# Moving the transposes of the probabilities behind the output projection, and splitting their copies between ScalarE and VectorE

## The chip, the cores and the metric

The kernel runs on one core of one Trainium2 chip. The metric is the device time of one execution in microseconds; lower is better. Engines are called by the profile's names: PE is TensorE (PEld its weight loads), DVE is VectorE, ACT is ScalarE, POOL is GpSimd, SP is SyncE. Each engine runs its own instructions in order; semaphores hold it where it needs another engine's result.

## The reference, cut to what matters

Batch 8, 512 tokens, width 512, context of 77 tokens with 384 features, 16 heads of 64. Everything is float32.

```python
def xattn(x, context, mask, g_norm, null_kv, Wq, Wkv, Wout, g_out):
    q = layer_norm(x, g_norm) @ Wq                       # [8, 512, 1024]
    k, v = split(context @ Wkv, 2)                       # [8, 77, 1024] each
    k, v = with null_kv as one more key and value        # 78 keys
    sim = (q * s) @ (k * s)^T per head, masked           # s = 64 ** -0.25
    out = (softmax(sim) @ v) @ Wout
    return layer_norm(out, g_out)
x = x + tanh(g_xattn) * xattn(layernorm(x), ctx, ...)
x = x + tanh(g_ffn) * (layernorm(x) @ W[idx] + b[idx])   # one of 8 experts, picked by argmax
```

## The kernel before, in words

**Units and slots.** The work of the eight batches is cut into units of two heads each (128 of the 1024 inner columns): 8 units a batch, 64 in all. The main part of the program is a row of 64 slots, `slot(b, u)` with b = 0..7 and u = 0..7, followed by three short drain slots. Batches 0, 1 and 7 are written out, batches 2 to 6 are a loop. All engines walk through the same slots. The large products (query and output projections, the expert) are done as three passes on split operands (`three`, lines 503 to 505: hi by hi, lo by hi, hi by lo).

**The software pipeline.** In slot g = 8b + u, PE does in this order: the query projection of unit g (12 matmuls into the bank `WORK`); 16 transposes of the probabilities of unit g-2 (`turn_prob`, line 576: half of them into bank `TURN`, half into the next); in slots that have it, the expert's product of one 128-token tile of the batch before (`feed_forward`, 12 matmuls); the output projection of unit g-3 (`project`, 12 matmuls over four 128-token tiles, into banks 0 to 3); the scores of unit g (`scores`, line 567, into banks `SCORE` and `WORK`); the products of the turned probabilities of unit g-2 with the values (`weigh_values`, line 610); and a transpose of a token tile, of the next batch's x in u = 0..3 (line 509) or of the normalised middle result in u = 4..7 (`turn_z`, line 582).

**ACT in a slot:** exp of unit g-1, the copy of the queries out of PSUM, the two copies of the turned probabilities into `p_t` (line 839, one for each of the two banks), in u = 2 four copies `y_out` of the finished output projection, in u = 4..7 the normalisation `zn` (line 818) of one token tile, the copy `o_hi` of the attended values (line 848), and a copy of the turned tile.

**DVE in a slot:** statistics of token tiles (x in u = 0, 1; y in u = 2, 3), the sum and the reciprocal of the softmax of unit g-1, in u = 4..7 a chain over one token tile of the batch before (`row`, `z_stat`, `z_mv`, `z_var`, `z_nmr`, with POOL's power `z_rstd` in its middle), the expert's result where there is one, then `unmask` (line 1062, two additions that read the scores of unit g), the row maximum `s_top`, and the remainders `o_lo` and of the turned tile.

**POOL** subtracts the maximum from the scores, raises variances to the power -1/2, multiplies the exponentials by the reciprocal sums, and adds the bias.

**Slots without an expert product.** `feed_forward` stands in u = 5, 6, 7 and in u = 0 of the next batch; not in u = 1 to 4, not in batch 0, and in batch 7 not in u = 7. So the slots that have DVE's z chain but no expert product are u = 4 of batches 1 to 7, and u = 7 of batch 7: eight.

**Waits around the change.** `weigh_values` waits for both copies of `p_t` (semaphore `s_pt`). The transposes wait for the probabilities (`s_prob`), for the remainder `o_lo` of the unit before, whose bank they overwrite, and for the bank of the last turned tile (`cross_free`); these three waits stand ahead of the last three matmuls of the query projection.

Of the kernel before, what the change touches and what calls it, by code (L numbers as in the profile page):

```python
# [27 lines left out]
ACT = mybir.ActivationFunctionType  # L28
AX = mybir.AxisListType

P = 128
EPS = 1e-5
MASKED = 3.0e38
DH = 64


def flamingo_program(nc, x, ctx_t, mask, g_xattn, g_ffn, g_norm, null_kv, w_q, w_kv, w_out, g_out,
                     ffn_w, ffn_b, ffn_logits, ffn_u, out):
    B, N, D = x.shape
    C, BJ = ctx_t.shape  # L40
    J = BJ // B
    JN = J + 1
# [20 lines left out]
    def sem(name):  # L63
        return stack.enter_context(nc.semaphore(name))
# [5 lines left out]
    with stack:  # L70
# [122 lines left out]
        s_q = sem("s_q")  # L193
        s_exp = sem("s_exp")
        s_pt = sem("s_pt")
        s_o_hi = sem("s_o_hi")
        s_xt_hi = sem("s_xt_hi")
        s_y = sem("s_y")
# [84 lines left out]
        def prob_bank(b, u, e):  # L283

            return SCORE + e if last_unit(b, u, 2) else TURN + e

        def value_bank(b, u):

# [209 lines left out]
        def _(pe):  # L498
# [98 lines left out]
            def weigh_values(b, u):  # L597

                g = b * NU + u
                vu = (u - 2) % NU  # L600
                when(pe, s_pt, 2 * (g - 1))
                if vu % HALF == 0:

                    vb = b if u >= 2 else b - 1
                    when(pe, s_v_in[vu // HALF], 16 * (vb + 1))
                    if isinstance(b, int) and b == 0:
                        pe.wait_ge(s_null_v, 16)
                for e in range(2):
                    cols = slice(vu * P + e * DH, vu * P + (e + 1) * DH)
                    mm = pe.matmul(ps[DH * e:DH * (e + 1), value_bank(b, u), :], v_sb[:, cols], p_t[:, e, :],  # L610
                                   start=True, stop=True)
                mm.then_inc(s_pv_mm, 1)
# [29 lines left out]
            def slot(b, u):  # L642
# [6 lines left out]
                if not (isinstance(b, int) and g == 0):  # L649
# [2 lines left out]
                cols = slice(u * P, (u + 1) * P)  # L652
                three(ps[:, WORK, :], [(wq_hi[:, c, cols], wq_lo[:, c, cols], xt_hi[:, par, c, :], xt_lo[:, par, c, :])
                                       for c in range(DC - 1)], True, False)
                if pv:
                    when(pe, s_prob, g - 1)
                    when(pe, s_o_lo, g - 2)
                    cross_free(b, u)
                three(ps[:, WORK, :], [(wq_hi[:, c, cols], wq_lo[:, c, cols], xt_hi[:, par, c, :], xt_lo[:, par, c, :])
                                       for c in range(DC - 1, DC)], False, True).then_inc(s_q_mm, 1)  # L660
                late = V_LATE.get(u, ()) if isinstance(b, int) and b == 0 else ()
# [3 lines left out]
                        pe.wait_ge(s_v_dve, 2 + u // 2)  # L665
                    values(late[0], (late[0] - 4) % 4)
                if pv:
                    for i in range(2 * TT):
                        turn_prob(b, u, i)
                when(pe, s_masked, 2 * g)  # L670
                if ff:
                    if u == HALF + 1 and not (isinstance(b, int) and b > 1):
# [12 lines left out]
                    when(pe, s_res, TT * (ff[0] - 1) + ff[1] + 1)  # L685
                if yv:
                    project(b, u, [TT - 1])
                else:
                    pe.matmul(ps[:, SCORE, 0:N], xt_hi[:, 1, 0, 0:P], xt_hi[:, 1, 0, :], start=True, stop=True)
                scores(u)  # L690
# [50 lines left out]
        def _(act):  # L741
# [91 lines left out]
            def prob_out(b, u):  # L833

                g = b * NU + u
                when(act, s_pv_mm, g - 2)
                for e in range(2):
                    when(act, s_pt_mm, 2 * (g - 2) + e + 1)
                    act.activation(p_t.rearrange("j e (t r n) -> j r (e t) n", r=2, n=DH)[:, e],  # L839
                                   ps[0:JN, prob_bank(b, u, e), :].rearrange("j (i n) -> j i n", n=DH),  # L840
                                   ACT.Copy).then_inc(s_pt, 1)

            def attended_hi(b, u):
                g = b * NU + u
# [4 lines left out]

            def slot(b, u):  # L850
                _, nxt, prev = has(b)
                g = b * NU + u
                sv, _ = unit_back(b, u, 1)
                pv, _ = unit_back(b, u, 2)
                xt, zt, ff = x_tile(b, u), z_tile(b, u), ff_tile(b, u)
                if sv:
                    exponential(b, u)
                when(act, s_s_mm, g)
                when(act, s_q_mm, g + 1)
                act.activation(q_sb[:], ps[:, WORK, :], ACT.Copy).then_inc(s_q, 1)  # L860
                if isinstance(b, int) and b == 0 and u in V_LATE:
                    values_left(V_LATE[u][0], (V_LATE[u][0] - 4) % 4)
                if pv:
                    prob_out(b, u)
                if prev and u == 2:
                    when(act, s_res_in, 16 * b)
                    for t in range(TT):
                        y_out(b, t)
                if zt is not None:
                    norm_z(b, zt)  # L870
                if pv:
                    attended_hi(b, u)
                if xt is not None:
                    x_hi(b + 1, xt, CROSS)
                if zt is not None:
                    z_hi(b, zt, CROSS)
                for n in splits_in(b, u):
                    if n == W_O + 2:
                        act.wait_ge(s_v_mm, 2 * VT)
                    split_hi(n)  # L880
# [20 lines left out]
        def _(dve):  # L901
# [164 lines left out]
            def total(b, u):  # L1066
# [4 lines left out]
                when(dve, s_prob, g - 1)  # L1071
                dve.reciprocal(s_rcp[:], s_sum[:]).then_inc(s_rcp_ok, 1)  # L1072

            def attended_lo(b, u):
                when(dve, s_o_hi, b * NU + u - 1)
                hi, lo = output_of(b, u, 2)
# [3 lines left out]
            def slot(b, u):  # L1080
# [27 lines left out]
                    dve.wait_ge(s_mask, 1)  # L1108
                if prev and u == 2:
                    y_stats(b, [0, 1])  # L1110
                when(dve, s_pt_mm, 2 * (g - 1))
                unmask(b, u, 1)
                unmask(b, u, 0)
                when(dve, s_masked, 2 * g + 2)
# [12 lines left out]
            def drain(u):  # L1127
                g = B * NU + u
                if unit_back(B, u, 1)[0]:
# [5 lines left out]
                    dve.tensor_tensor(prob[:, (u - 1) % 2, :, :], prob[:, (u - 1) % 2, :, :], spread(s_rcp[:]),  # L1135
                                      ALU.mult).then_inc(s_prob, 1)
                if unit_back(B, u, 2)[0]:
                    attended_lo(B, u)

            run(dve, slot, drain)  # L1140
# [166 lines left out]
```

## Time and profile before

| | us |
|---|---|
| median of 3 runs (707.16 to 708.53) | 707.92 |
| the profiled execution | 706.78 |
| its span | 704.9 |
| PE busy in the span | 691.3 (98%) |
| DVE busy | 484.4 (69%) |
| ACT busy | 297.8 (42%) |
| POOL busy | 249.1 (35%) |
| mean granted clock of TensorE, share of full speed | 0.997 |

The span runs from the first to the last instruction of the profiled execution; 1.9 us of its time lie outside. PE is busy nearly all the time, so the question is always what stands between two of its matmuls. A busy time in a row of one instruction runs from its start to its end; the next matmul starts before the end of the one ahead of it, so the pace is the distance from start to start.

### The profile page before, as it was taken

How to read it: one execution, taken by the hardware profiler on the slowest of the kernel's cores; microseconds unless marked ns; L12 is line 12 of the kernel's file. 1: busy time of each engine (PE TensorE's matmuls, PEld its weight loads, DVE VectorE, ACT ScalarE, POOL GpSimd, SP SyncE). 2: the span in 40 equal slices, each digit the busy share in tenths (PEclk: the TensorE clock that was granted, in tenths of full speed). 3: DMA queues.
4: the chain of work that ended last, by engine and by line, in shares of the span. 5: the costliest groups of instructions: out<-in, count | busy, mean ns of one | idle time of the engine just before them, and what ended most of it. 6: DMA issues, size and time to landing. Idle time of an engine off the chain costs nothing.

```text
span 704.9 us, 14880 instructions
## 1 busy us (share of the span) xinstructions
PE 691.3 (98%) x5753; PEld 499.8 (71%) x5753; DVE 484.4 (69%) x923; ACT 297.8 (42%) x491; POOL 249.1 (35%) x247
## 2 busy tenths in 40 slices
PE   8999999999999999999999999999999999999796
PEld 7977767677767777777767777777767777667565
DVE  5946757686667866687667766686767774586765
ACT  7534454543354424543345433543435342542421
POOL 2112424343333343244432443344433432244213
PEclk9999999999999999999999999999999999999999
DMA  7963322110231003100131003100120003000101
GB/s 236 333 221 103 110 87 69 56 25 10 70 101 40 10 1 128 54 24 9 54 113 39 9 0 128 54 24 9 54 83 9 9 0 129 11 1 30 61 15 75
DMA packets 29260, 45.69 MB, mean 65 GB/s; under 512 B 10642, under 2 KB 10658, under 8 KB 29226
## 3 DMA queue, kind: packets, MB, share of 16 engines
q1 hardware_dynamic: 28933, 44.87, 19.6%
q0 software_dynamic: 288, 0.35, 0.2%
q8 instruction: 24, 0.39, 0.2%
q14 instruction: 11, 0.08, 0.0%
q10 hardware_dynamic: 4, 0.00, 0.0%
HBM read 31.77 MB, written 13.43 MB: 64 GB/s over the span
## 4 chain that ended last, share of the span: by engine, by line
PE 94%; DVE 3%; ACT 1%; issue 1%; POOL 0%; DMA 0%; ACTq 0%; DVEq 0%
PE ps L503 24%; PE ps L505 22%; PE ps L504 22%; PE ps L610 9%; PE ps L567 6%; PE ps L576 5%; PE ps L509 3%; PE ps L582 2%; DVE row L1024 1%; DVE z_stat L1029 0%; DVE row L1017 0%; DVE y_stat L1146 0%; DMA route<-in_L_ffn_u 0%; DVE prob L1062 0%; ACT zn L818 0%
## 5 line engine op out<-in xcount | busy, mean ns | idle before, releaser
L1239 POOL TENSOR_TENSOR prob<-prob,s_top 128x624 f32<-128x624 f32 x63 | 77.8, 1234 | 181.0 <-DVE s_top L1115 181.0
L1062 DVE TENSOR_TENSOR prob<-ps,mask_bias 128x312 f32<-128x312 f32 x128 | 55.8, 478 | 116.1 <-PE ps L567 115.4
L848 ACT ACTIVATE o_hi<-ps 128x512 fp32r<-128x512 f32 x64 | 38.3, 598 | 188.1 <-PE ps L610 188.1
L503 PE MATMUL ps<-wo_hi,o_hi 128*128 128x512 f32 x256 | 105.3, 412 | 0.9 <-DVE o_lo L1077 0.9
L503 PE MATMUL ps<-xt_hi,wq_hi 128*128 (+1 forms) x256 | 105.6, 413 | 0.1
L505 PE MATMUL ps<-wo_lo,o_hi 128*128 128x512 f32 x256 | 101.3, 396 | 0.0
L504 PE MATMUL ps<-wo_hi,o_lo 128*128 128x512 f32 x256 | 101.1, 395 | 0.0
L505 PE MATMUL ps<-xt_lo,wq_hi 128*128 (+1 forms) x256 | 100.1, 391 | 0.0
L504 PE MATMUL ps<-xt_hi,wq_lo 128*128 (+1 forms) x256 | 100.1, 391 | 0.0
L1250 POOL TENSOR_TENSOR prob<-prob,s_rcp 128x624 f32<-128x624 f32 x63 | 81.8, 1298 | 34.6 <-DVE s_rcp L1072 34.6
L831 ACT ACTIVATE prob<-prob 128x624 f32<-128x624 f32 x64 | 46.5, 727 | 62.4 <-POOL prob L1239 60.8
L610 PE MATMUL ps<-p_t,v_sb 78*64 78x512 f32 x256 | 69.8, 624 | 1.2 <-ACT p_t L839 1.2
L839 ACT ACTIVATE p_t<-ps 78x512 f32<-78x512 f32 x128 | 69.1, 590 | 3.2 <-PE ps L576 3.2
L1069 DVE TENSOR_REDUCE s_sum<-prob 128x8 f32<-128x624 f32 x64 | 51.3, 801 | 21.7 <-ACT prob L831 21.4
L818 ACT ACTIVATE zn<-row,z_nmr,z_rstd 128x512 f32<-128x512 f32 x32 | 26.0, 816 | 90.3 <-DVE z_nmr L1046 90.3
L503 PEld LDWEIGHTS ps<-wo_hi,o_hi 128*128 128x128 f32 x256 | 48.2, 188 | 16.0 <-issue 1.5
L503 PEld LDWEIGHTS ps<-xt_hi,wq_hi 128*128 128x128 f32 x256 | 48.1, 188 | 14.6 <-issue 3.3
L505 PEld LDWEIGHTS ps<-wo_lo,o_hi 128*128 128x128 f32 x256 | 48.3, 189 | 11.4
L1204 POOL TENSOR_TENSOR z_rstd<-z_var,half_neg 128x1 f32<-128x1 f32 x32 | 17.6, 550 | 109.0 <-DVE z_var L1037 109.0
L567 PEld LDWEIGHTS ps<-k_sb,q_sb 64*64 64x64 f32 x2048 | 39.2, 133 | 23.1 <-issue 23.1
L505 PEld LDWEIGHTS ps<-xt_lo,wq_hi 128*128 128x128 f32 x256 | 48.1, 188 | 10.5
L504 PEld LDWEIGHTS ps<-wo_hi,o_lo 128*128 128x128 f32 x256 | 48.4, 189 | 9.3
(115 smaller groups left out, 1212.3 us busy)
## 6 DMA issues: line engine op xcount, KB each, us to landing
xin<-in_x SPq DMA_DIRECT2D x32, 256.0 KB, 2.9
x_res<-in_x SPq DMA_DIRECT2D x8, 1024.0 KB, 5.4
out<-row SPq DMA_DIRECT2D x30, 256.0 KB, 2.4
stage<-in_L_xattn_Wkv SPq DMA_DIRECT2D x6, 512.0 KB, 5.7
k_dram<-k_st SPq DMA_DIRECT2D x8, 308.0 KB, 5.4
k_sb<-k_dram SPq DMA_DIRECT2D x16, 154.0 KB, 2.6
v_sb<-v_dram SPq DMA_DIRECT2D x16, 154.0 KB
stage<-in_L_xattn_Wq SPq DMA_DIRECT2D x4, 512.0 KB, 6.3
```

Source lines behind the costliest of these rows:

```text
L503: pe.matmul(out_ap, a_hi, b_hi, start=(first and n == 0), stop=False)
L504: pe.matmul(out_ap, a_lo, b_hi, start=False, stop=False)
L505: mm = pe.matmul(out_ap, a_hi, b_lo, start=False, stop=(last and n == len(terms) - 1))
L567: mm = pe.matmul(ps[DH * c:DH * (c + 1), SCORE + e, t * JN:(t + 1) * JN], q_sb[rows, t * P + DH * c:t * P + DH * (c + 1)], k_sb[rows, u, : ...
L610: mm = pe.matmul(ps[DH * e:DH * (e + 1), value_bank(b, u), :], v_sb[:, cols], p_t[:, e, :], start=True, stop=True)
L831: act.activation(prob[:, i, :, :], prob[:, i, :, :], ACT.Exp).then_inc(s_exp, 1)
L839: act.activation(p_t.rearrange("j e (t r n) -> j r (e t) n", r=2, n=DH)[:, e], ps[0:JN, prob_bank(b, u, e), :].rearrange("j (i n) -> j i n ...
L848: act.activation(output_of(b, u, 2)[0], ps[:, value_bank(b, u), :], ACT.Copy).then_inc(s_o_hi, 1)
L1062: dve.tensor_tensor(prob[:, u % 2, TT * e:TT * (e + 1), :], psum_scores(e), mask_bias[:, bass.ds(b, 1), :].to_broadcast([P, TT, JN]), ALU. ...
L1069: dve.tensor_reduce(s_sum[:], prob[:, (u - 1) % 2, :, :], AX.X, ALU.add).then_inc(s_sum_ok, 1)
L1239: pool.tensor_tensor(prob[:, i, :, :], prob[:, i, :, :], spread(s_top[:]), ALU.subtract)\
L1250: pool.tensor_tensor(prob[:, i, :, :], prob[:, i, :, :], spread(s_rcp[:]), ALU.mult)\
```

## The change

The 16 transposes move from behind the query projection to behind the last tile of the output projection, directly ahead of the scores. The three waits of the transposes move to behind the query projection. ACT now copies one of the two banks only; DVE copies the other (`prob_out` on DVE, a `tensor_copy`, new semaphore `s_pt_dve`), ahead of `unmask`. `weigh_values` waits for both semaphores. In u = 2 ACT does three of the four `y_out` ahead of its copy and one behind. In the drain slots DVE's copy stands ahead of `attended_lo`, and in the first of them behind the softmax's last steps of unit 63, which DVE does there.

```diff
@@ PE, weigh_values
-                when(pe, s_pt, 2 * (g - 1))
+                when(pe, s_pt, g - 1)
+                when(pe, s_pt_dve, g - 1)
@@ PE, slot
                 three(ps[:, WORK, :], [... for c in range(DC - 1)], True, False)
-                if pv:
-                    when(pe, s_prob, g - 1)
-                    when(pe, s_o_lo, g - 2)
-                    cross_free(b, u)
                 three(ps[:, WORK, :], [... for c in range(DC - 1, DC)], False, True).then_inc(s_q_mm, 1)
...
                 if pv:
-                    for i in range(2 * TT):
-                        turn_prob(b, u, i)
+                    when(pe, s_prob, g - 1)
+                    when(pe, s_o_lo, g - 2)
+                    cross_free(b, u)
                 when(pe, s_masked, 2 * g)
...
                 if yv:
                     project(b, u, [TT - 1])
+                    for i in range(2 * TT):
+                        turn_prob(b, u, i)
+                elif pv:
+                    pe.matmul(ps[:, SCORE, 0:N], xt_hi[:, 1, 0, 0:P], xt_hi[:, 1, 0, :], start=True, stop=True)
+                    for i in range(2 * TT):
+                        turn_prob(b, u, i)
                 else:
                     pe.matmul(ps[:, SCORE, 0:N], xt_hi[:, 1, 0, 0:P], xt_hi[:, 1, 0, :], start=True, stop=True)
                 scores(u)
@@ ACT, prob_out
-                for e in range(2):
-                    when(act, s_pt_mm, 2 * (g - 2) + e + 1)
-                    act.activation(p_t.rearrange(...)[:, e], ps[0:JN, prob_bank(b, u, e), :].rearrange(...), ACT.Copy).then_inc(s_pt, 1)
+                when(act, s_pt_mm, 2 * (g - 2) + 1)
+                act.activation(turned(0), ps[0:JN, prob_bank(b, u, 0), :].rearrange("j (i n) -> j i n", n=DH),
+                               ACT.Copy).then_inc(s_pt, 1)
@@ ACT, slot
+                if prev and u == 2:
+                    when(act, s_res_in, 16 * b)
+                    for t in range(TT - 1):
+                        y_out(b, t)
                 if pv:
                     prob_out(b, u)
                 if prev and u == 2:
-                    when(act, s_res_in, 16 * b)
-                    for t in range(TT):
-                        y_out(b, t)
+                    y_out(b, TT - 1)
@@ DVE
+            def prob_out(b, u):
+                g = b * NU + u
+                when(dve, s_pv_mm, g - 2)
+                when(dve, s_pt_mm, 2 * (g - 1))
+                dve.tensor_copy(turned(1), ps[0:JN, prob_bank(b, u, 1), :].rearrange("j (i n) -> j i n", n=DH))\
+                    .then_inc(s_pt_dve, 1)
@@ DVE, slot
                 if prev and u == 2:
                     y_stats(b, [0, 1])
-                when(dve, s_pt_mm, 2 * (g - 1))
+                if pv:
+                    prob_out(b, u)
                 unmask(b, u, 1)
                 unmask(b, u, 0)
@@ DVE, drain
                 if unit_back(B, u, 2)[0]:
+                    prob_out(B, u)
                     attended_lo(B, u)
```

Two places of the program in which the order changes. First PE in the loop's slot u = 4, before, from the end of the query projection (`xt_lo,wq_hi`) to the tile transpose; `ident,prob` are the transposes of the probabilities, `wo` the output projection.

```order
L505 MATMUL ps<-xt_lo,wq_hi 128x512
L576 MATMUL ps<-ident,prob 78x64 x16
L503 MATMUL ps<-wo_hi,o_hi 128x512
L504 MATMUL ps<-wo_hi,o_lo 128x512
L505 MATMUL ps<-wo_lo,o_hi 128x512
...
L567 MATMUL ps<-k_sb,q_sb 64x78 x16
L610 MATMUL ps<-p_t,v_sb 64x512 x2
L582 MATMUL ps<-ident,zn 128x128 x4
```

The same place of PE, now (line numbers are the changed kernel's, five to six higher).

```order
L510 MATMUL ps<-xt_lo,wq_hi 128x512
L508 MATMUL ps<-wo_hi,o_hi 128x512
L509 MATMUL ps<-wo_hi,o_lo 128x512
...
L510 MATMUL ps<-wo_lo,o_hi 128x512
L581 MATMUL ps<-ident,prob 78x64 x16
L572 MATMUL ps<-k_sb,q_sb 64x78 x16
L616 MATMUL ps<-p_t,v_sb 64x512 x2
L587 MATMUL ps<-ident,zn 128x128 x4
```

The transposes have gone from between query and output projection to the scores, and only the scores stand between them and the products with the values that read their copies.

Then DVE in the loop's slot u = 4, before, from the softmax's sum to the reading of the scores; `z_nmr` is the last link of the z chain.

```order
L1069 TENSOR_REDUCE s_sum<-prob 128x8
L1072 RECIPROCAL s_rcp<-s_sum 128x8
L1024 SCALAR_TENSOR_TENSOR row<-row,y_rstd,x_res 128x512
L1029 BN_STATS z_stat<-row 128x6
L1033 BN_AGGR z_mv<-z_stat 128x2
L1037 TENSOR_SCALAR z_var<-z_mv 128x1
L1046 SCALAR_TENSOR_TENSOR z_nmr<-z_mv,z_rstd 128x1
L307 REGISTER_ALU
L1062 TENSOR_TENSOR prob<-ps,mask_bias 128x312 x2
```

And now.

```order
L1038 BN_STATS z_stat<-row 128x6
L1042 BN_AGGR z_mv<-z_stat 128x2
L1046 TENSOR_SCALAR z_var<-z_mv 128x1
L1055 SCALAR_TENSOR_TENSOR z_nmr<-z_mv,z_rstd 128x1
L1088 COPY p_t<-ps 78x8x64
L312 REGISTER_ALU
L1071 TENSOR_TENSOR prob<-ps,mask_bias 128x312 x2
```

DVE's copy of the turned probabilities has come in behind the whole z chain and ahead of the reading of the scores.

## Rows read from the trace of the kernel before

**Rows 1.** The page: busy time of PE, and the chain that ended last.
```profile
PE 691.3 (98%) x5753; PEld 499.8 (71%) x5753; DVE 484.4 (69%) x923; ACT 297.8 (42%) x491; POOL 249.1 (35%) x247
...
PE 94%; DVE 3%; ACT 1%; issue 1%; POOL 0%; DMA 0%; ACTq 0%; DVEq 0%
```

**Rows 2.** Timeline of PE, slot u = 4, batch 3: start us, duration us, engine, line, operation.
```profile
300.53 1.08 PE L610 MATMUL ps<-p_t,v_sb 78*64 78x512 f32 x4
...
304.56 0.39 PE L505 MATMUL ps<-xt_lo,wq_hi 128*128 x1
304.88 0.65 PE L576 MATMUL ps<-ident,prob 64*78 64x64 f32 x16
305.46 0.50 PE L503 MATMUL ps<-wo_hi,o_hi 128*128 128x512 f32 x1
305.79 0.39 PE L504 MATMUL ps<-wo_hi,o_lo 128*128 128x512 f32 x1
306.02 0.39 PE L505 MATMUL ps<-wo_lo,o_hi 128*128 128x512 f32 x1
...
308.11 0.40 PE L505 MATMUL ps<-wo_lo,o_hi 128*128 128x512 f32 x1
308.44 0.77 PE L567 MATMUL ps<-k_sb,q_sb 64*64 64x78 f32 x32
309.14 1.08 PE L610 MATMUL ps<-p_t,v_sb 78*64 78x512 f32 x4
310.15 0.66 PE L582 MATMUL ps<-ident,zn 128*128 128x128 f32 x4
```

**Rows 3.** Timeline of all engines in the first drain slot.
```profile
664.86 0.64 PE L576 MATMUL ps<-ident,prob 64*78 64x64 f32 x16
665.01 0.81 DVE L1135 TENSOR_TENSOR prob<-prob,s_rcp 128x624 f32<-128x624 f32 x1
665.60 1.08 ACT L839 ACTIVATE p_t<-ps 78x512 f32<-78x512 f32 x2 [1.70 <-PE ps L576]
666.73 1.08 PE L610 MATMUL ps<-p_t,v_sb 78*64 78x512 f32 x4 [1.22 <-ACT p_t L839]
```

**Rows 4.** Groups by line: count, busy us, mean ns of one, idle before.
```profile
L839 ACT ACTIVATE p_t<-ps 78x512 f32<-78x512 f32 x128 | 69.1, 590 | 3.2 <-PE ps L576 3.2
L1115 DVE TENSOR_REDUCE s_top<-prob 128x8 f32<-128x624 f32 x64 | 51.4, 804 | 2.2
L980 DVE TENSOR_SCALAR k_st<-ps 128x308 f32<-128x308 f32 x8 | 3.6, 466 | 0.0
L944 DVE COPY v_st<-ps 128x512 f32<-128x512 f32 (+1 forms) x5 | 3.4, 690 | 1.3 <-PE ps L505 1.1
```

**Rows 5.** Timeline of DVE, ACT and POOL, same stretch as rows 2.
```profile
300.66 0.87 DVE L1062 TENSOR_TENSOR prob<-ps,mask_bias 128x312 f32<-128x312 f32 x2 [1.45 <-PE ps L567]
...
301.71 0.60 ACT L848 ACTIVATE o_hi<-ps 128x512 fp32r<-128x512 f32 x1 [3.68 <-PE ps L610]
...
302.34 0.69 DVE L1077 TENSOR_TENSOR o_lo<-ps,o_hi 128x512 fp32r<-128x512 f32 x1
...
307.94 1.23 POOL L1250 TENSOR_TENSOR prob<-prob,s_rcp 128x624 f32<-128x624 f32 x1
308.01 1.18 DVE L1046 SCALAR_TENSOR_TENSOR z_nmr<-z_mv,z_rstd 128x1 f32<-128x1 f32 x1 [0.66 <-POOL z_rstd L1204]
...
309.23 0.81 ACT L818 ACTIVATE zn<-row,z_nmr,z_rstd 128x512 f32<-128x512 f32 x1 [2.59 <-DVE z_nmr L1046]
309.28 0.87 DVE L1062 TENSOR_TENSOR prob<-ps,mask_bias 128x312 f32<-128x312 f32 x2
```

**Rows 6.** Timeline of DVE: reading of the scores in other slots, idle before in brackets.
```profile
320.66 0.87 DVE L1062 TENSOR_TENSOR prob<-ps,mask_bias 128x312 f32<-128x312 f32 x2 [1.89 <-PE ps L567]
...
372.07 0.87 DVE L1062 TENSOR_TENSOR prob<-ps,mask_bias 128x312 f32<-128x312 f32 x2 [0.79 <-PE ps L567]
...
627.95 0.86 DVE L1062 TENSOR_TENSOR prob<-ps,mask_bias 128x312 f32<-128x312 f32 x2
...
659.52 0.87 DVE L1062 TENSOR_TENSOR prob<-ps,mask_bias 128x312 f32<-128x312 f32 x2
```

More of the change, by code:

```diff
@@ L195, in flamingo_program @@
         s_pt = sem("s_pt")
+        s_pt_dve = sem("s_pt_dve")
         s_o_hi = sem("s_o_hi")
@@ L285, in prob_bank, with turned @@
             return SCORE + e if last_unit(b, u, 2) else TURN + e
+        def turned(r):
+            return p_t.rearrange("j e (t r n) -> j r (e t) n", r=2, n=DH)[:, r]
         def value_bank(b, u):
@@ L836, in prob_out @@
                 when(act, s_pv_mm, g - 2)
-                for e in range(2):
-                    when(act, s_pt_mm, 2 * (g - 2) + e + 1)
-                    act.activation(p_t.rearrange("j e (t r n) -> j r (e t) n", r=2, n=DH)[:, e],
-                                   ps[0:JN, prob_bank(b, u, e), :].rearrange("j (i n) -> j i n", n=DH),
-                                   ACT.Copy).then_inc(s_pt, 1)
+                when(act, s_pt_mm, 2 * (g - 2) + 1)
+                act.activation(turned(0), ps[0:JN, prob_bank(b, u, 0), :].rearrange("j (i n) -> j i n", n=DH),
+                               ACT.Copy).then_inc(s_pt, 1)
             def attended_hi(b, u):
```

## The prediction, made before the changed kernel was run

> **What bounds the kernel now.** I read three views. The page first: the reader is to see that PE is busy 98% of the span and holds 94% of the chain that ended last [rows 1]. So only what stands between two matmuls counts. Second, PE's timeline over one whole slot, for its pace: inside a product the matmuls start 0.23 us apart (305.79, 306.02), but at three seams it is 0.32 to 0.33: query projection to transposes (304.56 to 304.88), first to second matmul behind the transposes (305.46 to 305.79), output projection to scores (308.11 to 308.44) [rows 2]. PE waits for nobody there. Third, the other engines in that same slot, to see how near they are: DVE begins to read the scores at 309.28, with no idle time ahead of it, 0.09 us behind the end of `z_nmr` (308.01 + 1.18 = 309.19) [rows 5]; the scores ended at 308.44 + 0.77 = 309.21 [rows 2]. In this slot DVE is exactly in time and has no reserve. In other slots it has idled 0.79 to 1.89 us before [rows 6].
>
> **The seams on PE.** From the last matmul of the query projection to the products with the values it takes 309.14 - 304.56 = 4.58 us before: 0.32 to the transposes, 0.58 for them, 0.33 to the second matmul of the output projection, 2.32 for its other ten steps, 0.33 to the scores, 0.70 for them [rows 2]. After: the output projection follows at the plain pace, 0.23 + 0.23 + 2.32, then 0.32 to the transposes. Two seams of 0.10 are gone. If the transposes took 0.58 and the scores 0.70 as before, the products with the values would start 2.78 + 0.32 + 1.28 = 4.38 us after that last matmul: 0.20 saved a slot.
>
> **The new wait.** Before, the output projection (2.65 us) lay between the transposes and the products that read their copies. Now only the scores do, and the copies are not covered. The first drain slot shows this sequence bare: transposes start at 664.86, ACT's copy at 665.60, so 0.74 us later, 0.10 behind their end; two copies take 1.08; the products start 0.05 behind their end (665.60 + 1.08 = 666.68 to 666.73) [rows 3]. One copy on ACT is 0.59 [rows 4]. DVE's copy has no row of its own. The nearest is DVE's plain copy of 512 columns out of PSUM, 0.690 us; the bounds are 0.466 for 308 columns out of PSUM and 0.804 for 624 columns read once [rows 4]. I take 0.69, since columns and source are the same; the target's order in pieces of 64 costs ACT nothing visible (0.590 for its copy in such pieces against 0.60 for a plain one) [rows 4, 5]. With 0.06 to 0.10 from the transposes' end (0.65 after their start [rows 2]) to the start of the copy, DVE ends 0.65 + 0.06 + 0.69 = 1.40 after that start, ACT at about 1.32, and the products can start at 1.45. PE could have started them at 1.28. It waits 0.17.
>
> So an ordinary slot takes 2.78 + 0.32 + 1.45 = 4.55 against 4.58. By differences finer than the rows' rounding I would not trust more than -0.02 us a slot. 62 slots of the main part have transposes: 62 x -0.02 = -1.2 us. With the bounds of DVE's copy: at 0.466 ACT's copy is the later one and the products start at 1.32 + 0.05 = 1.37, -0.10 a slot, -6.2 us in all; at 0.804 they start at 1.56, +0.09 a slot, +5.6 us.
>
> The Trainium skill (VectorE: DVE Perf Modes, the section on the TRN2 errata) prices a VectorE copy out of PSUM at 120 cycles plus one per column at 0.96 GHz, an estimate of 0.66 us here. The sum by that price would be 1.9 us lower; the trace's copy of that size took 0.69 us, and that is used.
>
> **The eight slots in which DVE is late.** DVE's copy stands behind the z chain and ahead of reading the scores. Wherever DVE idles ahead of that reading, the copy fits: it must start 0.74 us ahead of the products, about 0.9 us ahead of where the reading starts now, and the smallest idle time is 0.79 in u = 2, where it is made of waiting for ACT's `y_out`, which now comes earlier because the output projection does; 1.89 in u = 5 [rows 6]. In u = 4 there is none [rows 5]. There are eight slots of the kind, with a z chain and no expert product: u = 4 of seven batches and u = 7 of the last; in the last batch both show no idle time either [rows 6].
>
> Their sum, counted from the start of the score reading in u = 3 (300.66): `z_nmr` ends at 309.19 and the next DVE instruction starts at 309.28, 8.62 later [rows 5]. The copy now starts there, ends at 8.62 + 0.69 = 9.31, and the products start at 9.36. Also, in u = 3 the products start 0.13 ahead of the reading now (300.53 and 300.66) [rows 2, 5] and will start 0.03 behind it (1.45 against the scores' end at 1.28 - 0.70 + 0.77 = 1.35 and 0.07 on). So `o_hi`, which follows the products, comes 0.16 later, and `o_lo`, which starts 0.03 behind `o_hi`'s end (301.71 + 0.60, 302.34) [rows 5], with it, and so the rest of DVE's chain. Products to products: 9.36 + 0.16 - 0.03 = 9.49 us, against 309.14 - 300.53 = 8.61 before [rows 2]. That is +0.88, or +0.90 over an ordinary slot after the change. 8 x 0.90 = +7.2 us. Bounds: +0.70 if nothing is passed on by `o_hi`, +1.05 with the slower copy, so +5.6 to +8.4.
>
> Why PE gets none of it back: its work is the same, and it had no idle time to give. What is late next in such a slot is hidden: `zn` on ACT starts at `z_nmr`'s end and takes 0.81, its transpose stands 1.01 behind the products (309.14 to 310.15) [rows 2, 5], which now are later than it needs. In the slot behind, with an expert product, DVE has 1.89 of idle time to take up the delay [rows 6].
>
> **The smaller edits.** The waits moved behind the query projection are for things long done (no idle time ahead of the transposes in rows 2): nothing. The moved `y_out`: its first three follow the tiles of the projection, 0.69 us each against 0.60 for a copy, so ACT is free when the transposes end: nothing; if it were not, the products of seven slots would wait up to 0.6, +4 at most. ACT's halved copying: nothing, ACT is idle before `o_hi` (3.68) [rows 5]. ACT's `zn` now stands behind a copy that comes later: it starts 0.65 + 0.07 + 0.59 = 1.31 after the transposes, ends at 2.12, and is needed at 1.45 + 1.01 = 2.46: nothing. First drain slot: ACT needs one copy, to 666.20, DVE's stands behind its multiplication (ends 665.82) and ends near 666.55, so the products start 0.15 earlier than 666.73 [rows 3]: -0.15.
>
> **The sum.** -1.2 + 7.2 - 0.15 = +5.9 us. The profiled execution took 706.78, its span 704.9 with 1.9 outside; after, 712.7. The median of the runs shown, 707.92, is 1.14 above the profiled one; on it the forecast is 713.8 us, 0.8% slower.
>
> **The rivals.**
>
> *A, the forecast:* 713.8, own range 711 to 717. Chance 0.64.
>
> *B, the seams alone decide.* The copies end ahead of the scores and DVE catches up in u = 4. The seams would give 62 x -0.20 = -12.4, so 695.5. For it: the seams are plain in rows 2. Against: it needs products 1.28 after the transposes start, and the copy on ACT alone, the faster one, gives 1.37 [rows 3, 4]. A half of it (one of the two hidden) gives 701 to 705. Chance of any such case 0.08. The Trainium skill (TensorEngine Tiling (Array Packing), Key Properties) says that changing the tiling mode drains TensorE; by that rule a slot has one change fewer, which is this gain, and the trace agrees with 0.10 us at either side of the transposes.
>
> *C, balance.* DVE's copy is as short as its lower bound (-6.2), and the late slots cost about 8 x 0.72 = 5.8, since the copy in them is shorter too: 707.92 - 0.6, about 707.3, no change. Or the z chain turns out not to hold the copy, which leaves -1.2: 706.7. Against: DVE's order is fixed, the copy is behind `z_nmr`. Chance 0.13.
>
> *D, the copy is slow* on DVE, 0.80, from its target in pieces: +5.6 + 8 x 1.01 - 0.15 = +13.5, so 721.4. It decides from a copy over 0.70 on: every slot pays. Against: ACT does not slow down with the same target. Chance 0.10.
>
> *E, the change does not do what it says:* the transposes are no cheaper next to the scores, since their tile shapes differ (64*78 and 64*64 [rows 2]) and the seam to the output projection comes back at the scores. It changes nothing in A, because the products wait for the copies at 1.45 anyway; with hidden copies (B) it would halve the gain. Chance 0.05, at 712 to 716.
>
> **How the numbers follow.** What a measurement of this kernel can tell from no change is about 0.2%, 1.4 us. Slower (A, D, E): 0.64 + 0.10 + 0.05 = 0.79, of which I give 0.02 to no change; faster: B with 0.08 and 0.02 of C, 0.10; no change: the rest, 0.13. The range 708 to 718 holds A, E and the upper part of C; it leaves out B and D.
>
> **What the changed profile would show.** PE: the first matmul of the output projection 0.23 behind the query projection's last; transposes 0.32 behind the last of the output projection; products with the values 1.45 behind the transposes, with PE idle ahead of them and named to DVE's copy in nearly all 62 slots, about 0.17 each and about 1.0 in eight. DVE: the copy 0.69 long, directly behind `z_nmr` in u = 4; its idle time ahead of the score reading mostly gone. u = 3 to u = 4, products to products, 9.5 us. The forecast is wrong if the products start under 1.35 behind the transposes, or if u = 4 takes less than 9 us.

## The result, and the profile after

The changed kernel takes 721.07 us (median of 4, 720.56 to 721.51), the kernel before beside it 708.22 (median of 4): ratio 1.0181, 95% interval 1.0163 to 1.0200. The change makes the kernel 1.8% slower. The direction was forecast, the size was not: 713.8 us was predicted, 5.9 us of loss instead of 12.9, and the time lies outside the range of 708 to 718.

The profiled execution took 720.56 us with a span of 718.6, against 706.78 and 704.9. From the page of the changed kernel, busy time and chain, and from its groups by line the two that are new or changed:

```profile
PE 685.9 (95%) x5753; PEld 506.8 (71%) x5753; DVE 523.6 (73%) x987; ACT 266.4 (37%) x427; POOL 247.8 (34%) x247
...
PE 74%; DVE 15%; issue 4%; DMA 3%; ACT 2%; POOL 1%; SPq 0%; DVEq 0%; ACTq 0%
...
L1088 DVE COPY p_t<-ps 78x512 f32<-78x512 f32 x64 | 43.9, 685 | 84.8 <-PE ps L581 84.8
...
L616 PE MATMUL ps<-p_t,v_sb 78*64 78x512 f32 x256 | 69.1, 611 | 20.4 <-DVE p_t L1088 16.6
```

Against [rows 1] PE has lost 3 points of its span, and DVE has gone from 3% to 15% of the chain. The last row says why: ahead of the products with the values PE stood idle for 20.4 us, 16.6 of them until DVE's copy had ended. The copy itself takes 0.685 us, as priced.

PE's timeline from the query projection's end in u = 4 of batch 3, and the products of the slot before; it answers to [rows 2]:

```profile
305.67 1.08 PE L616 MATMUL ps<-p_t,v_sb 78*64 78x512 f32 x4 [0.27 <-DVE p_t L1088]
...
309.68 0.39 PE L510 MATMUL ps<-xt_lo,wq_hi 128*128 x1
309.91 0.39 PE L508 MATMUL ps<-wo_hi,o_hi 128*128 128x512 f32 x1
310.14 0.39 PE L509 MATMUL ps<-wo_hi,o_lo 128*128 128x512 f32 x1
...
312.46 0.40 PE L510 MATMUL ps<-wo_lo,o_hi 128*128 128x512 f32 x1
312.79 0.65 PE L581 MATMUL ps<-ident,prob 64*78 64x64 f32 x16
313.36 0.77 PE L572 MATMUL ps<-k_sb,q_sb 64*64 64x78 f32 x32
314.92 1.08 PE L616 MATMUL ps<-p_t,v_sb 78*64 78x512 f32 x4 [0.79 <-DVE p_t L1088]
```

Two seams are shorter, as predicted: 0.23 from query to output projection, 0.23 to its second matmul, and 0.33 to the transposes, where the sum had 0.32. From the scores' start to the products it is 1.56 here instead of 0.70. The slot, products to products, takes 9.25 us, against 8.61 before and 9.49 forecast.

The other engines in the same place, and an ordinary slot (u = 3, first four rows); it answers to [rows 3, 5]:

```profile
304.05 0.64 PE L581 MATMUL ps<-ident,prob 64*78 64x64 f32 x16
304.73 0.59 ACT L847 ACTIVATE p_t<-ps 78x512 f32<-78x512 f32 x1 [2.75 <-PE ps L581]
304.83 0.69 DVE L1088 COPY p_t<-ps 78x512 f32<-78x512 f32 x1 [0.93 <-PE ps L581]
305.46 0.87 DVE L1071 TENSOR_TENSOR prob<-ps,mask_bias 128x312 f32<-128x312 f32 x2
...
313.00 1.18 DVE L1055 SCALAR_TENSOR_TENSOR z_nmr<-z_mv,z_rstd 128x1 f32<-128x1 f32 x1 [0.66 <-POOL z_rstd L1223]
...
314.10 0.67 DVE L1088 COPY p_t<-ps 78x512 f32<-78x512 f32 x1
314.21 0.81 ACT L827 ACTIVATE zn<-row,z_nmr,z_rstd 128x512 f32<-128x512 f32 x1 [0.16 <-DVE z_nmr L1055]
```

In u = 3 DVE's copy starts 0.78 behind the transposes' start, ends at 1.47, and the products follow at 1.62 (305.67): 0.15 behind the copy's end, where 0.05 was taken. In u = 4 the copy is late by the z chain, as forecast: it starts at 314.10, 0.08 ahead of the end of `z_nmr` in its row (313.00 + 1.18 = 314.18), and 0.64 after ACT's copy of the same slot.

A third loss is in the slots with an expert product. PE's output projection and DVE's result in u = 7 of batch 3:

```profile
346.50 0.68 DVE L1066 TENSOR_TENSOR row<-ps,row 128x512 f32<-128x512 f32 x1
...
347.01 0.39 PE L510 MATMUL ps<-wo_lo,o_hi 128*128 128x512 f32 x1
347.32 0.47 PE L508 MATMUL ps<-wo_hi,o_hi 128*128 128x512 f32 x1
347.63 0.39 PE L509 MATMUL ps<-wo_hi,o_lo 128*128 128x512 f32 x1
348.19 0.64 PE L581 MATMUL ps<-ident,prob 64*78 64x64 f32 x16
```

The last tile of the projection waits for the expert's result (`s_res`). The result ends at 346.50 + 0.68 = 347.18, the tile starts at 347.32 instead of 347.24, and its second matmul comes 0.31 later instead of 0.23: a short wait, but 0.14 to 0.15 in all. Before, the 0.57 us of the transposes ahead of the projection covered it. How thin that cover was stands in the trace of before, in u = 5 of batch 3: the result, and the first matmul of the last tile.

```profile
318.10 0.68 DVE L1057 TENSOR_TENSOR row<-ps,row 128x512 f32<-128x512 f32 x1
...
319.03 0.39 PE L503 MATMUL ps<-wo_hi,o_hi 128*128 128x512 f32 x1
```

The result ends at 318.78, 0.25 us ahead of the tile that needs it; in u = 6 and 7 it is 0.63 to 0.64. A block of 0.57 us that leaves from ahead of the projection uses up the first and nearly all of the others.

Where the 12.9 us are: from the products of the first slot that has them to those of slot 63 the trace shows 63.87 to 659.31 before (595.4 us) and 64.62 to 673.35 after (608.7): 13.3 us, all of the loss in the row of slots. The start differs by 0.75 us and the drain and end by 0.3 the other way; between the traces of all kernels these parts differ by more than that. In every trace the granted clock is 1.00 over the whole row of slots, so that rows of slots are compared at one level of the clock.

### The profile page after: what moved, and what is told of

Its sections match the earlier page's. It is cut to its first block, busy times and chain, and to the rows that moved or that the text cites. A ratio compares the mean times of both kernels' runs of the same rounds, so it can differ in the third digit from the quotient of the medians.

```text
span 718.6 us, 14950 instructions
## 1 busy us (share of the span) xinstructions
PE 685.9 (95%) x5753; PEld 506.8 (71%) x5753; DVE 523.6 (73%) x987; ACT 266.4 (37%) x427; POOL 247.8 (34%) x247
## 4 chain that ended last, share of the span: by engine, by line
PE 74%; DVE 15%; issue 4%; DMA 3%; ACT 2%; POOL 1%; SPq 0%; DVEq 0%; ACTq 0%
PE ps L508 19%; PE ps L509 18%; PE ps L510 18%; PE ps L616 9%; PE ps L581 5%; DVE p_t L1088 5%; PE ps L587 2%; PE ps L514 2%; PE ps L572 2%; DVE row L1033 1%; DMA ctx_in<-in_ctx 1%; DVE z_stat L1038 1%; DVE s_sum L1078 1%; DVE xt_lo L945 1%; DVE row L1026 1%
## 5 line engine op out<-in xcount | busy, mean ns | idle before, releaser
L847 ACT ACTIVATE p_t<-ps 78x512 f32<-78x512 f32 x64 | 38.0, 593 | 233.8 <-PE ps L581 233.7
L1088 DVE COPY p_t<-ps 78x512 f32<-78x512 f32 x64 | 43.9, 685 | 84.8 <-PE ps L581 84.8
L508 PE MATMUL ps<-wo_hi,o_hi 128*128 128x512 f32 x256 | 103.1, 403 | 1.2 <-DVE o_lo L1094 0.9
L616 PE MATMUL ps<-p_t,v_sb 78*64 78x512 f32 x256 | 69.1, 611 | 20.4 <-DVE p_t L1088 16.6
L1228 POOL TENSOR_TENSOR row<-row,bias 128x512 f32<-128x512 f32 x32 | 40.6, 1272 | 82.4 <-ACT zn L827 82.4
L1094 DVE TENSOR_TENSOR o_lo<-ps,o_hi 128x512 fp32r<-128x512 f32 x64 | 44.3, 692 | 22.2 <-ACT o_hi L855 21.9
L1078 DVE TENSOR_REDUCE s_sum<-prob 128x8 f32<-128x624 f32 x64 | 51.2, 799 | 11.3 <-ACT prob L840 11.2
L867 ACT ACTIVATE q_sb<-ps 128x512 f32<-128x512 f32 x64 | 38.4, 601 | 54.5 <-PE ps L510 54.5
L508 PEld LDWEIGHTS ps<-xt_hi,wq_hi 128*128 128x128 f32 x256 | 48.2, 188 | 13.7 <-DVE prob L1071 3.2
L510 PEld LDWEIGHTS ps<-wo_lo,o_hi 128*128 128x128 f32 x256 | 48.7, 190 | 11.2
```

What stands on the lines that cost most here:

```text
L508: pe.matmul(out_ap, a_hi, b_hi, start=(first and n == 0), stop=False)
L510: mm = pe.matmul(out_ap, a_hi, b_lo, start=False, stop=(last and n == len(terms) - 1))
L1078: dve.tensor_reduce(s_sum[:], prob[:, (u - 1) % 2, :, :], AX.X, ALU.add).then_inc(s_sum_ok, 1)
L1088: dve.tensor_copy(turned(1), ps[0:JN, prob_bank(b, u, 1), :].rearrange("j (i n) -> j i n", n=DH))\
L1094: dve.tensor_tensor(lo, ps[:, value_bank(b, u), :], hi.bitcast(F32), ALU.subtract)\
L1228: pool.tensor_tensor(row[:, t, :], row[:, t, :], bias[:], ALU.add).then_inc(s_x1b, 1)
```

## The experiments

Each ran in three timing rounds beside the kernel before, with ratios against it. "Row of slots" is the stretch just named, in microseconds, read from each trace.

**One semaphore for both copies.** Theory at this point: besides the bare copies, each further semaphore that an instruction must wait for costs time behind the last release.

```diff
-                when(pe, s_pt, g - 1)
-                when(pe, s_pt_dve, g - 1)
+                when(pe, s_pt, 2 * (g - 1))
...
-                    .then_inc(s_pt_dve, 1)
+                    .then_inc(s_pt, 1)
```

> Changed kernel, but both copies of the turned probabilities raise one semaphore, and PE waits for it once instead of for two semaphores. The changed kernel took 721.07 us; from DVE's copy end to the products with the values it shows 0.147 us in most slots and 0.103 us in u = 2 and u = 6. Theory W (each further wait that an instruction has stands as an instruction of its own and costs time behind the last release): 0.147 becomes 0.05 to 0.10, transposes to products 1.61 becomes 1.52 to 1.57, 62 slots give 2.5 to 6 us: 715 to 718.5. Rival R (PE needs 0.15 us to start again after any stall): no change, 721.

716.66 us, ratio 1.0122 (1.0100 to 1.0145). In the trace:

```profile
302.37 0.64 PE L580 MATMUL ps<-ident,prob 64*78 64x64 f32 x16
...
303.15 0.69 DVE L1086 COPY p_t<-ps 78x512 f32<-78x512 f32 x1 [0.88 <-PE ps L580]
...
303.90 1.08 PE L614 MATMUL ps<-p_t,v_sb 78*64 78x512 f32 x4 [0.18 <-DVE p_t L1086]
```

The copy ends at 303.84 and the products start at 303.90, 0.06 behind it instead of 0.15: transposes to products 1.53. Rival R falls. The second wait cost 0.09 a slot, and 0.05 in u = 2 and u = 6, where the changed kernel shows 0.10. The row of slots is 605.0, 3.8 less.

The waits also stand in the trace of the changed kernel, as instructions of their own of an engine's sequencer (the q behind its name). Between 303 and 306 us, durations in ns, starts in us:

```profile
L312 DVEq EVENT_SEMAPHORE  x1: 21/21/21, 304.8 to 304.8; - x1
...
L312 PEldq EVENT_SEMAPHORE  x1: 51/51/51, 305.6 to 305.6; - x1
```

The first stands directly ahead of DVE's copy (304.83), the second ahead of the products (305.67). In the kernel with one semaphore the second is gone; the first goes with the next edit.

**One wait at DVE's copy.** The wait for the products of the unit before is implied by the transposes, which stand behind them on PE.

```diff
             def prob_out(b, u):
                 g = b * NU + u
-                when(dve, s_pv_mm, g - 2)
                 when(dve, s_pt_mm, 2 * (g - 1))
```

> Changed kernel without DVE's wait for the products of the unit before, which the transposes already imply. Theory W: DVE's copy starts 0.71 us behind the transposes' start, as it does in u = 0 of the loop, instead of 0.78; transposes to products 1.55 instead of 1.61 in the 54 ordinary slots, nothing in the eight late ones: -3.6 us, 717.5. Rival R (0.78 is the time from PE to DVE in this place, u = 0 is an exception for another reason): 721.

719.69 us, ratio 1.0172 (1.0149 to 1.0194). The copy starts earlier, as forecast by theory W:

```profile
303.46 0.64 PE L581 MATMUL ps<-ident,prob 64*78 64x64 f32 x16
...
304.17 0.69 DVE L1087 COPY p_t<-ps 78x512 f32<-78x512 f32 x1 [0.77 <-PE ps L581]
...
305.00 1.08 PE L616 MATMUL ps<-p_t,v_sb 78*64 78x512 f32 x4 [0.20 <-DVE p_t L1087]
```

0.71 instead of 0.78, products at 1.54. The time gained is 1.4 us and not 3.6: in u = 7 of the loop the output projection now takes 3.22 to 3.47 us to the transposes instead of 3.03, for its wait for the expert's result. The interval overlaps that of the changed kernel; the row of slots, 607.0 against 608.7, says the same as the times. What is won at one wait comes up at another; that led to the two experiments on DVE's order below.

**ACT copies both banks.**

```diff
-                when(act, s_pt_mm, 2 * (g - 2) + 1)
-                act.activation(turned(0), ps[0:JN, prob_bank(b, u, 0), :]..., ACT.Copy).then_inc(s_pt, 1)
+                for e in range(2):
+                    when(act, s_pt_mm, 2 * (g - 2) + e + 1)
+                    act.activation(turned(e), ps[0:JN, prob_bank(b, u, e), :]..., ACT.Copy).then_inc(s_pt, 1)
```

> Changed kernel, but ACT copies both banks and DVE none; the transposes stay ahead of the scores. From the first theory (the copies are bare between transposes and products): ACT starts at 0.68 to 0.74 behind the transposes, two copies take 1.08, so the products start 1.83 to 1.9 behind them: +0.25 us against the changed kernel in 54 slots (+13.5), and in the eight late slots 1.85 instead of 2.13 (-2.2): about 732 us. Rival L (what costs is above all DVE's place behind the z chain and DVE's load): clearly faster than 721 us.

737.57 us, ratio 1.0424 (1.0401 to 1.0447).

```profile
301.57 0.65 PE L580 MATMUL ps<-ident,prob 64*78 64x64 f32 x16
...
302.25 1.08 ACT L846 ACTIVATE p_t<-ps 78x512 f32<-78x512 f32 x2 [0.67 <-PE ps L580]
...
303.38 1.08 PE L614 MATMUL ps<-p_t,v_sb 78*64 78x512 f32 x4 [0.46 <-ACT p_t L846]
```

1.81 from transposes to products, where 1.83 to 1.9 was expected; u = 4 is as short as the rest. The time is 5 us above the expectation, since in u = 5, 6, 7 of the loop the projection takes 3.28 to 3.37 to the transposes: the wait for the expert's result again. With moved transposes the split is right, and rival L falls.

**The split alone.** Transposes, their waits and `y_out` at their old places, DVE copies one bank ahead of reading the scores.

```diff
                 if pv:
                     for i in range(2 * TT):
                         turn_prob(b, u, i)
                 when(pe, s_masked, 2 * g)
...
                 if yv:
                     project(b, u, [TT - 1])
-                    for i in range(2 * TT):
-                        turn_prob(b, u, i)
```

> The kernel before with the split alone: transposes at their old place behind the query projection, DVE copies one bank ahead of reading the scores. Theory (only the slots in which DVE has no idle time ahead of the scores pay): transposes to products unchanged at 4.25 or 7.05 us in all slots but eight, and there 0.7 to 0.9 us later: 708.2 + 8 x 0.8 = 714.6 us. Rival (DVE's added 44 us of work cost in every slot): over 718 us. Rival (the late slots are not what costs): 708 to 709 us.

714.19 us, ratio 1.0078 (1.0055 to 1.0101). The row of slots is 602.3, +6.8. The loop's other slots are within 0.06 of before (u = 5: 11.39, u = 3: 8.63); in its u = 4:

```profile
310.90 1.18 DVE L1050 SCALAR_TENSOR_TENSOR z_nmr<-z_mv,z_rstd 128x1 f32<-128x1 f32 x1 [0.66 <-POOL z_rstd L1218]
311.33 0.77 PE L572 MATMUL ps<-k_sb,q_sb 64*64 64x78 f32 x32
312.01 0.68 DVE L1083 COPY p_t<-ps 78x512 f32<-78x512 f32 x1
...
312.83 1.08 PE L616 MATMUL ps<-p_t,v_sb 78*64 78x512 f32 x4 [0.72 <-DVE p_t L1083]
```

The products start 1.50 behind the scores instead of 0.70: 0.80 each. This is the forecast's late slot, without the other effects. The eight slots together take 6.5 us more, so DVE's 44 us of added work cost next to nothing anywhere else.

**The copy ahead of `z_nmr`** in the slots with a z chain and no expert product.

```diff
                 if zt is not None:
                     x1(b, zt, b)
                     x1_stats(b, zt)
+                    if not ff:
+                        prob_out(b, u)
                     z_shift(b, zt)
...
-                if pv:
+                if pv and (zt is None or ff):
                     prob_out(b, u)
```

> Changed kernel, but in the eight slots with a z chain and no expert product DVE's copy stands ahead of z_nmr instead of behind it (it still comes behind z_var). Theory Z (the copy is late there only because it stands behind z_nmr): transposes to products 1.61 us as in the other slots instead of 2.13, 8 x 0.5 = 4 us less than the changed kernel's 721.07: about 717. Rival (DVE as a whole is full in that slot, moving one instruction shifts the wait to the turned tile behind, which needs z_nmr and zn): the seam behind the products grows by what the wait ahead of them loses, 720 to 721 us.

721.40 us, ratio 1.0171 (1.0137 to 1.0206): no gain. In u = 4 the products start 1.61 behind the transposes, as theory Z said. But the slot behind took it back. PE and DVE in u = 5:

```profile
324.43 0.68 DVE L1066 TENSOR_TENSOR row<-ps,row 128x512 f32<-128x512 f32 x1
...
324.49 0.39 PE L510 MATMUL ps<-wo_lo,o_hi 128*128 128x512 f32 x1
325.26 0.47 PE L508 MATMUL ps<-wo_hi,o_hi 128*128 128x512 f32 x1 [0.38 <-DVE row L1066]
```

The projection stands for the expert's result, which stands behind `z_nmr` on DVE: 3.49 us to the transposes instead of 2.97 in the changed kernel. Theory and rival were both partly wrong: the wait moved, but a slot further on, not to the turned tile. The row of slots is 608.4, 0.4 less. In the changed kernel the late slot was cover for the slot behind it.

**The expert's result ahead of `z_nmr`.**

```diff
                     x1_stats(b, zt)
-                    z_shift(b, zt)
                 if ff:
                     result(*ff, SCORE)
+                if zt is not None:
+                    z_shift(b, zt)
```

> Changed kernel, but DVE does the expert's result ahead of z_nmr instead of behind it. Observed in the changed kernel: the output projection takes 2.97 to 3.03 us from first matmul to transposes in u = 5, 6, 7 of the loop and 2.88 elsewhere; its last tile waits for that result. Theory P (moving the transposes away from ahead of the output projection took away 0.57 us of cover from this wait): 2.88 in all of them, 20 slots x 0.09 to 0.15 = 2 to 3 us less than 721.07: 718 to 719. Rival (the longer projection has to do with the pace of the matmuls behind an expert product): unchanged, 721.

717.97 us, ratio 1.0120 (1.0089 to 1.0152). The projection takes 2.89 to the transposes in all slots with an expert product. 3.1 us gained by the times, 2.5 in the row of slots (606.2); theory P holds.

**Both orders.** The two edits together.

> Changed kernel with DVE's two orders only: the copy ahead of z_nmr in the eight slots, and the expert's result ahead of z_nmr in the others; both semaphores and both waits as in the changed kernel. The first of these edits alone gave nothing (721.40), since the next slot's projection then waited 0.5 us longer for the expert's result; the second alone gave 3.1. Theory V (the late slot's delay served as cover for the slot behind it, so the two edits are worth more together): 8 x 0.52 + 20 x 0.12 = 6.5 us less than 721.07, 714.5; what is left to the kernel with all four edits (705.3) is then 62 x 0.15 us of waits as instructions of their own. Rival (the edits only add up): 718.

714.17 us, ratio 1.0089 (1.0063 to 1.0116). Alone they gave -0.3 and 3.1 us, together 6.9. Row of slots 602.3, 6.5 less than in the changed kernel, where the two edits alone gave 0.4 and 2.5.

**All four edits:** one semaphore, one wait at the copy, both orders.

> Changed kernel with four edits together: one semaphore for both copies, DVE's copy with one wait, the copy ahead of z_nmr in the eight slots, the expert's result ahead of z_nmr in the others. Theory (these are all the costs beyond the bare copies): transposes to products 1.455 in every slot, output projection 2.88 in every slot, so a slot takes 0.21 less at the seams and 0.18 more at the copies than in the kernel before: 708.1 - 62 x 0.03 = 706 us, no more than 1 us of drain and start on top: 705.5 to 708. Rival (something further, such as DVE's 44 us of added work): over 710 us.

705.33 us (median of 10), beside 708.53; ratio 0.9958, interval 0.9935 to 0.9981. It beats both kernels, the one before by 0.4%. An ordinary slot is now

```profile
307.40 0.65 PE L580 MATMUL ps<-ident,prob 64*78 64x64 f32 x16
...
307.98 0.77 PE L571 MATMUL ps<-k_sb,q_sb 64*64 64x78 f32 x32
...
308.08 0.59 ACT L845 ACTIVATE p_t<-ps 78x512 f32<-78x512 f32 x1 [2.76 <-PE ps L580]
308.12 0.69 DVE L1085 COPY p_t<-ps 78x512 f32<-78x512 f32 x1 [1.15 <-PE ps L580]
...
308.86 1.08 PE L614 MATMUL ps<-p_t,v_sb 78*64 78x512 f32 x4
```

(u = 4 of batch 3): DVE's copy at 0.72, its end at 1.41, products at 1.46 behind the transposes. Row of slots 593.8.

**The same four edits with the transposes at their old place.**

> Split copies with the transposes at their old place behind the query projection, and all four edits (one semaphore, one wait at DVE's copy, DVE's two orders). The kernel with the same edits and moved transposes took 705.33. Theory M (with the late slots mended the split is free at the old place, and the move of the transposes is worth 0.21 at the seams less 0.18 at the bare copies): as the kernel before, 708 to 709, so the move alone is worth 2 to 3 us. Rival (the gain of the kernel with four edits comes from its orders on DVE and not from the move): 705 to 706.

708.48 us, ratio 0.9993 (0.9974 to 1.0012): the kernel before. Its row of slots is 595.4, the same as before; with the move it is 593.8. So the move alone is worth 1.6 us by the traces, 0.03 a slot. The medians say 3, but the intervals of the two ratios overlap and the profiled executions differ in the granted clock behind the row of slots (0.83 here against 0.92 in the 13 us from its end), so 1.6 is the better figure.

**The tile transpose between scores and products.** All four edits' orders, and PE turns the token tile first, so that it covers the copies; ACT copies the bank that the tile needs.

```diff
+                if early(b, u):
+                    when(pe, s_pt, g - 1)
+                    turn_x(...) if xt is not None else turn_z(...)
                 if pv:
                     weigh_values(b, u)
```

> As the kernel with all four edits, and the transpose of the token tile stands between the scores and the products with the values in all slots with x tiles and in those with a z tile and an expert product (49 or more slots), so that the copies lie beside scores and tile transpose. ACT copies the bank that the tile transpose needs, DVE the other, each waited for by one semaphore. ACT turns the tile's copy ahead of o_hi. Theory (only the bare time of the copies eats the seams' gain): tile transpose 1.36 us behind the transposes' start (ACT's copy), products 0.41 later, 2.79 from the transposes to the next query projection against 0.575 + 0.70 + 1.01 + 0.41 = 2.70 before: -0.21 + 0.09 = -0.12 a slot, 50 x -0.12 = -6 and the rest as in the kernel with the four edits: 701 to 703 us. Rival (o_lo comes too late for the output projection since the products come later, or DVE's order of x_lo and o_lo makes PE wait): above 706 us.

716.44 us, ratio 1.0093 (1.0059 to 1.0128). The theory failed.

```profile
334.84 0.65 PE L585 MATMUL ps<-ident,prob 64*78 64x64 f32 x16
335.41 0.77 PE L576 MATMUL ps<-k_sb,q_sb 64*64 64x78 f32 x32
...
335.55 0.59 ACT L856 ACTIVATE p_t<-ps 78x512 f32<-78x512 f32 x1 [1.39 <-PE ps L585]
336.20 0.66 PE L591 MATMUL ps<-ident,zn 128*128 128x128 f32 x4
336.78 1.08 PE L621 MATMUL ps<-p_t,v_sb 78*64 78x512 f32 x4
337.79 0.50 PE L512 MATMUL ps<-xt_hi,wq_hi 128*128 x1
```

The tile starts 1.36 behind the transposes, as expected, but the products come 0.58 after it and not 0.41. They do not stand for DVE's copy, which had ended 0.57 before. The trace of the kernel before has the tile (310.15 [rows 2]) directly ahead of the query projection, both 128*128, at 0.41:

```profile
310.56 0.48 PE L503 MATMUL ps<-xt_hi,wq_hi 128*128 x1
```

So here a 128*128 block cost 0.17 us more ahead of smaller tiles than ahead of its like. In u = 0 to 3 of the loop a slot takes 0.17 to 0.21 more than with the four edits, in u = 6 and 7 about 0.1. u = 5 shows 11.87 instead of 11.36, but it has to be read with u = 4, which shows 8.25 instead of 8.58: only in u = 4 do the products stand ahead of the tile, so the stretch from products to products is cut at another place, and the two together take 0.18 more. The row of slots is 602.2, 8.3 over the four edits. The profiled executions differ by 11.5 in span, and most of the rest, 2.6, lies behind the row, where TensorE has the lower level of its clock for longer: the granted clock is 0.83 in the first 13.7 us and 0.92 in the 34.3 us after them, against 0.92 in 12.8 and 0.97 in 32.5 us with the four edits. That this is the cause of the 2.6 is not shown by a run.

## Why the prediction was wrong

The traces take the measured +13.3 of the row of slots apart in three steps, each with a kernel: 593.8 (all four edits) to 595.4 (before) is the bare move, -1.6; 593.8 to 602.3 (both orders, but two waits as in the change) is +8.4 for waits, which the sum does not have; 602.3 to 608.7 is +6.5 for DVE's order, where the sum has +7.2.

**The seams: right.** 0.23, 0.23 and 0.32 were forecast; 0.23, 0.23 and 0.33 are there. By themselves they bring the products 0.20 us forward in a slot, as forecast.

**The bare copies: right in mechanism, mis-sized in one term, and this is the step that failed.** "The products can start at 1.45" was built from the first drain slot, where PE's products wait for one semaphore. The changed code gives them two, and DVE's copy two as well. ACT's copy in that drain slot has two waits already, and the trace of before shows one of them as an instruction of its own, ahead of the copy at 665.60:

```profile
L307 ACTq EVENT_SEMAPHORE  x1: 17/17/17, 665.5 to 665.5; - x1
```

So the row at hand carried the price of a second wait (0.74 behind the transposes' start, where the loop's slots have 0.68 for ACT without such an instruction); of its 0.06 to 0.10 behind the transposes' end the sum took the lower value for DVE. Measured: the copy starts at 0.78 instead of 0.71, the products 0.15 behind its end instead of 0.05 (0.10 in u = 2 and 6), so 1.61. "-0.02 a slot" became +0.13. With one wait at either place the trace shows 1.455 in all slots but two, the number of the forecast, and the bare move is -1.6 where -1.2 was forecast. The diff showed both added waits, and the sum has no term for either; of the waits that it does name it says that they are for things long done and cost nothing. The Trainium skill (Perfetto Trace Analysis, Identifying Dependency Chains) says that an instruction that waits for several engines may have extra semaphore instructions inserted ahead of it. The trace agrees for the products, which wait for ACT and DVE, and shows the same at DVE's copy, whose two semaphores are both PE's. One such instruction ahead of the copy was worth 0.07 us and the one ahead of the products 0.05 to 0.09, each taken away by itself in the runs above.

**The price of DVE's copy: right.** 0.69 was taken, 0.685 measured.

**The late slots: right in place and cause, over-sized each, and short in reach.** The loop's u = 4 takes 9.25 to 9.27 instead of 8.61, +0.64 where +0.88 was forecast; over an ordinary slot after the change it is +0.52 instead of +0.90. Most of the difference is that the losses of an ordinary slot were already paid: in u = 3 the products stand 0.21 behind the start of the score reading (305.46 to 305.67), where the sum has 0.03. Another part is that the copy starts 0.08 ahead of the end of `z_nmr`, while 0.09 was added for a gap as ahead of the score reading. The split alone shows 0.80 in these slots.

**"What is late next ... is hidden": wrong.** The text looked for what is late on DVE ahead of the score reading, found 1.89 us of idle time [rows 6], and stopped there. The expert's result is waited for earlier in the same slot, by the projection's last tile, and there the transposes had been the cover. The change removed 0.57 us of cover from a wait that had 0.25 to 0.64 us to spare; no idle time in the profile of before showed it, because it never ended last, but the rows of the result and of the tile did. Cost: 2.5 us in the changed kernel (608.7 to 606.2), and more where no late slot ahead hides it.

**The drain:** -0.15 forecast. In its place: transposes to products 1.62 in the first drain slot against 1.87 before, so the products gain 0.25 there; but the whole drain differs from run to run by 1.7 us (12.0 to 13.7 between kernels), and TensorE's clock falls to its lower level there. In the kernel before and in the changed one the granted clock is 0.89 in 15 us (an estimate from it: 3.3 us at half speed), and it falls behind a stretch in which PE was busy for 7.5 of 11.2 us in the one and for 1.8 of 2.7 us in the other. In the kernel with one wait at DVE's copy it is 1.00 in the whole drain, the shortest of all, in others 0.83. Nothing can be said of 0.15.

**The rivals.** Rival D, a loss in every slot (721.4 us), came closest in number, but by another mechanism: it put it on a slow copy, and the copy was not slow. Rival E's seam at the scores cost nothing, as said: scores follow the transposes at 0.57. Neither of the two signs of being wrong that the prediction names came up (1.61 is over 1.35, and 9.25 over 9), for both look for a cost that is missing and not for one that is added.

## What to carry to other kernels

Price a wait by its place and not by its data: behind the last release on the path, a further semaphore that an instruction waits for cost 0.05 to 0.09 us here, and the two such places in some 60 slots made more than half of the loss. When a block is moved away from a place, list the waits that stand behind that place up to the next block and ask of each how late its releaser may be; a wait that never showed idle time can have been covered by just the block that leaves. The margin can be read beforehand: the start of what waits less the end of what it waits for. If two engines are both nearly late, mending one alone can give nothing: here two orders gave -0.3 and 3.1 us alone and 6.9 together.

## What the runs showed of the hardware

DVE's copy behind the transposes on PE started 0.71 us after their start with one wait and 0.78 with two. In u = 0 of the loop it started at 0.71 with both waits in the program, and there the trace has no separate semaphore instruction between the transposes and it. PE's products started 0.055 us behind the copy's end with one semaphore, 0.10 to 0.15 with two. The copy of 512 columns out of PSUM took 0.685 us on DVE and 0.593 on ACT. A block of 128*128 transposes between blocks of 64*64 and 78*64 tiles cost 0.17 us more to its successor than ahead of a 128*128 block (0.58 against 0.41).
